# Pair tiles built from triangles of points, a new order in the first two slots, and the squares' low parts on POOL

**Profiler page.** One profiled execution on the slowest core, in us unless ns is written; L12 is line 12 of the kernel. 1 busy time (PEld: TensorE's weight loads), 2 busy tenths in 40 slices (PEclk: granted clock), 3 DMA queues, 4 the chain that ended last, 5 costly groups with the idle time before them and its releaser, 6 DMA issues.

```text
span 578.1 us, 10856 instructions
## 1 busy us (share of the span) xinstructions
PE 550.1 (95%) x3186; PEld 483.1 (84%) x3186; DVE 472.1 (82%) x816; ACT 470.0 (81%) x983; POOL 480.9 (83%) x407
## 2 busy tenths in 40 slices
PE   5788788999999999999999999999999999999998
PEld 3476677878888888988988998898889889889988
DVE  4688888888888898888889888888988888888740
ACT  4698888889888888888888888888888888888740
POOL 6998899899989888889988888898888899888800
PEclk9799999999999999999999999999999999999999
DMA  8999999999899989999999989999999989988210
GB/s 318 331 352 317 326 312 304 306 305 295 267 306 332 307 298 290 279 324 287 288 301 312 303 268 305 315 296 293 313 285 281 325 292 300 295 304 285 52 52 10
DMA packets 66489, 163.78 MB, mean 283 GB/s; under 512 B 10112, under 2 KB 18816, under 8 KB 66432
## 3 DMA queue, kind: packets, MB, share of 16 engines
q1 hardware_dynamic: 66432, 163.09, 88.0%
HBM read 139.98 MB, written 2.10 MB: 246 GB/s over the span
## 4 chain that ended last, share of the span: by engine, by line
PE 71%; ACT 10%; DMA 6%; issue 5%; POOL 4%; DVE 2%; SPq 1%; ACTq 0%; DVEq 0%; POOLq 0%
PE acc L397 12%; PE acc L399 11%; PE acc L398 11%; PE fin L448 6%; PE fin L449 6%; PE fin L450 6%; DMA outs<-w_dram 5%; PE pg L433 5%; PE pg L431 5%; PE pg L432 5%; ACT fh L510 4%; PE turn L409 4%; PE acc L392 2%; POOL fl L761 2%; ACT gh L552 1%
## 5 line engine op out<-in xcount | busy, mean ns | idle before, releaser
L761 POOL TENSOR_TENSOR fl<-fs,fh 128x512 fp32r<-128x512 f32 x192 | 249.7, 1304 | 42.8 <-ACT fh L510 40.1
L397 PE MATMUL acc<-fh,w0h 128*128 128x512 f32 x384 | 160.3, 417 | 15.3 <-ACT x L533 10.1
L756 POOL TENSOR_TENSOR fs<-xr,xs 128x512 f32<-128x512 f32 x128 | 163.0, 1295 | 0.9 <-DMA xr<-xb_dram 0.8
L647 DVE TENSOR_TENSOR fp<-xl,xr 128x512 f32<-128x512 f32 x192 | 133.5, 697 | 31.4 <-ACT xl L517 18.4
L399 PE MATMUL acc<-fl,w0h 128*128 128x512 f32 x384 | 151.9, 395 | 0.0
L398 PE MATMUL acc<-fh,w0l 128*128 128x512 f32 x384 | 151.5, 395 | 0.0
L651 DVE TENSOR_TENSOR fl<-fp,fh 128x512 fp32r<-128x512 f32 x192 | 131.9, 687 | 23.1 <-ACT fh L510 18.2
L510 ACT ACTIVATE fh<-fp 128x512 fp32r<-128x512 f32 x192 | 114.5, 596 | 36.3 <-PE acc L399 30.6
L666 DVE TENSOR_TENSOR gl<-pg,gh 128x320 fp32r<-128x320 f32 x252 | 117.0, 486 | 25.8 <-ACT gh L552 20.6
L510 ACT ACTIVATE fh<-fs 128x512 fp32r<-128x512 f32 x192 | 121.4, 632 | 10.8 <-PE acc L399 8.6
L552 ACT ACTIVATE gh<-pg 128x320 fp32r<-128x320 f32 x252 | 105.5, 439 | 18.4 <-PE pg L433 17.6
(11 more groups left out here) (67 smaller groups left out, 724.0 us busy)
## 6 DMA issues: line engine op xcount, KB each, us to landing
xr<-xb_dram SPq DMA_DIRECT2D x192, 512.0 KB, 5.7
xbd<-xdhl SPq DMA_DIRECT2D x256, 80.0 KB, 4.0
xs<-xa_dram SPq DMA_DIRECT2D x64, 256.0 KB, 4.1
xdr<-xd_dram SPq DMA_DIRECT2D x64, 160.0 KB, 3.9
xp<-xpairs_dram SPq DMA_DIRECT2D x32, 256.0 KB, 4.3
outs<-w_dram SPq DMA_DIRECT2D x9, 256.0 KB, 6.6
out_dram<-outs SPq DMA_DIRECT2D x7, 256.0 KB, 5.8
fs<-w0a_dram SPq DMA_DIRECT2D x1, 256.0 KB, 4.8
```

What stands on the lines that cost most here:

```text
L397: nc.tensor.matmul(acc[:, :], w0h[:, t, :], fh[:, t, :], start=t == 0, stop=False)
L647: nc.vector.tensor_tensor(f_at(t), xl[:, :], xr[:, gi % 2, t, :], ALU.mult).then_inc(prod_dve, 1)
L756: nc.gpsimd.tensor_tensor(f_at(t), xr[:, gi % 2, t, :], xs[:, gi % 2, :], ALU.mult)\
L761: nc.gpsimd.tensor_tensor(fl[:, t, :], f_at(t), fh[:, t, :], ALU.subtract).then_inc(low_pool, 1)
```

**Timings so far.**

| | us |
|---|---|
| median of 3 runs | 582.6 (582.31 to 584.89) |
| the profiled execution, its own time | 579.92 |
| its span in the profile | 578.1 |
| PE busy | 550.1 (95%) |
| PE weight loads busy | 483.1 (84%) |
| DVE busy | 472.1 (82%) |
| ACT busy | 470.0 (81%) |
| POOL busy | 480.9 (83%) |
| bytes moved by DMA | 163.78 MB, mean 283 GB/s |

**Reference program.**

```python
def ref(x, W0, W1):                    # x: B=2048, m=39, D=16
    x0 = x; xk = x; outs = []
    for W in (W0, W1):                 # H = 128 both
        Wr = W.reshape(m, xk.shape[1], 128)
        xk = einsum('bid,bjd,ijh->bhd', x0, xk, Wr)
        outs.append(xk)
    return sum(concatenate(outs, axis=1), axis=-1)
```

**Change tried.** A row of labels now names three points and three more for each partition. The partition's left row is an apex; two of its right tiles hold the other two points of a triangle, so that the pair of those two is a product of two right tiles. Tile 1 is that product: it needs no tile of its own, and five right tiles are loaded for a group in place of six (in parts of 2, 2 and 1). `xdr` gets a second buffer and its load goes out a group earlier. W0's and W1's raw pieces lie in other buffers (`w1r` is new). In the first two slots the order of products, high parts and loads is another. The low part of the squares goes from DVE to POOL, behind the low part of tile 5.

```diff
+PLACE = {0: 0, 2: 1, 3: 2, 4: 3, 5: 4}
+BOTH_RIGHT = 1
+NR = len(PLACE)
+PARTS = (slice(0, 2), slice(2, 4), slice(4, 5))
+PART_OF = {0: 0, BOTH_RIGHT: 0, 2: 0, 3: 1, 4: 1, 5: 2}
+HIGH_FIRST = (0, 1, 2, 3, 4, 5)
-WARM = 10
+WARM = 9
...
+def triples():
+    def point(x, i):
+        return HALF * (i % 3) + x % HALF
+    yield from ((point(x, 0), point(x, 1), point(x, 2)) for x in range(HALF))
+    for x in range(HALF):
+        for y in range(x + 1, HALF):
+            for i in range(3):
+                yield point(x, i), point(y, i), point((x + y) * (HALF + 1) // 2, i + 1)
...
-        xr = sb("xr", [P, 2, NT, GC])
+        xr = sb("xr", [P, 2, NR, GC])
-        xdr = sb("xdr", [P, 2, NQ, MI])
+        xdr = sb("xdr", [P, 2, 2, NQ, MI])
+        w1r = sb("w1r", [P, NW, H])
-        w0a_raw = [fs[:, SBUF_F[4], :].rearrange("p (t h) -> p t h", h=H),
-                   xr[:, 1, NT - 1, :].rearrange("p (t h) -> p t h", h=H)]
+        w0a_raw = [xr[:, 1, NR - 1, :].rearrange("p (t h) -> p t h", h=H),
+                   w1r[:, :, :]]
...
 # sync, a slot of chunk()
                     if more3:
-                        wait_product(sp, g + 1, 0)
                         wait_product(sp, g + 1, 4)
+                        wait_product(sp, g + 1, 2)
                         load_x(j, gi + 3)
                         load_right(j, gi + 3, 0)
...
-                    if not (last and gi + 1 >= CB):
-                        sp.wait_ge(xd_low, g + 2)
-                    if more2:
-                        load_xd(g + 2)
...
+                    if not (last and gi + 1 >= CB):
+                        sp.wait_ge(xd_low, g + 2)
+                    if more3:
+                        load_xd(g + 3)
...
 # scalar, before the first chunk
             high(0, 0, True)
+            high(0, 1, True)
             act.wait_ge(w0_sum, 1)
             nc.scalar.activation(w0h[:, 0:W0_PART, :], w0a_raw[0], COPY).then_inc(w0_high, 1)
-            high(0, 1, True)
             high(0, 2, True)
+            high(0, 3, True)
             high(0, 4, True)
-            high(0, 3, True)
...
 # vector, chunk()
-                    if more:
+                    if more and g:
                         product(j, gi + 1, 0, False)
...
-                    if gi % 2 == 0 and prev:
-                        squares_low(CP * j + gi // 2)
...
 # gpsimd, product()
-                if t == POOL_PROD[0]:
+                if t == BOTH_RIGHT:
+                    left, place = xr[:, gi % 2, PLACE[0], :], PLACE[2]
+                else:
                     pool.wait_ge(xs_in[gi % 2], 16 * nth(j, gi))
-                pool.wait_ge(xr_in[t // 2][gi % 2], 16 * nth(j, gi))
+                    left, place = xs[:, gi % 2, :], PLACE[t]
+                pool.wait_ge(xr_in[PART_OF[t]][gi % 2], 16 * nth(j, gi))
                 if not fresh:
                     wait_low(pool, g - 1, t)
-                nc.gpsimd.tensor_tensor(f_at(t), xr[:, gi % 2, t, :], xs[:, gi % 2, :], ALU.mult)\
-                  .then_inc(prod_pool, 1)
+                nc.gpsimd.tensor_tensor(f_at(t), xr[:, gi % 2, place, :], left, ALU.mult).then_inc(prod_pool, 1)
...
 # gpsimd, chunk()
                     if g:
                         low(g, 5)
+                    if gi % 2 == 0 and g:
+                        wait_low(pool, g, 5)
+                        squares_low(CP * j + gi // 2)
+                        pool.wait_ge(sq_ready, CP * j + gi // 2 + 1)
                     if more:
                         low(g + 1, 1)
                         xd_split(g + 1, gi + 1)
...
-                    if gi == (CB - 1 if second else 5) and not first:
+                    if gi == 5 and not first:
                         first_out(j - 1, not odd)
 
             product(0, 0, 1, True)
             low(0, 1)
-            pool.wait_ge(w0_ready, 1)
             product(0, 0, 4, True)
             low(0, 4)
+            product(0, 1, 1, False)
             low(0, 5)
             xd_split(0, 0)
```

More of the change, by code:

```diff
@@ L21 @@
 TILES = NT + 1
-LOADED = range(NT)
+HALF = M // 3
+PLACE = {0: 0, 2: 1, 3: 2, 4: 3, 5: 4}
[3 more added lines that the diff above has]
+PART_OF = {0: 0, BOTH_RIGHT: 0, 2: 0, 3: 1, 4: 1, 5: 2}
+STARS = (3, 4, 5)
 LEFT = range(18, 30)
@@ L44 @@
 HIGH = (0, 1, 2, 4, 3, 5)
-NU = NT // 2
+HIGH_FIRST = (0, 1, 2, 3, 4, 5)
+NU = len(PARTS)
 W0_PART = 4
@@ L70, in pieces_before, with labels @@
     return min(-(-row // NW), PIECES)
[L73 to L79, removed]
+def triples():
[6 more added lines that the diff above has]
+                yield point(x, i), point(y, i), point((x + y) * (HALF + 1) // 2, i + 1)
+def labels():
+    system = list(triples())
+    whole = {k * len(system) // P for k in range(P)}
+    count = [0] * M
+    rows = []
+    for triple in (system[k] for k in sorted(whole)):
+        apex = min(triple, key=lambda v: (count[v], v))
+        count[apex] += 1
+        rows.append((apex, *(v for v in triple if v != apex)))
+    pairs = [(t[k], t[l]) for n, t in enumerate(system) if n not in whole
+             for k, l in ((0, 1), (0, 2), (1, 2))]
+    pairs += [(i, i) for i in range(M) if i not in LEFT]
+    cap = [len(STARS) * c for c in count]
+    held = {v: [] for v in range(M)}
     def settle(pair, tried):
@@ L98, in pair_slots @@
         assert settle(pair, set())
-    free = {v: [(t, m) for t in LOADED for m in range(v, P, M)] for v in cap}
-    return [(*free[v].pop(), v, i + j - v) for v, got in held.items() for i, j in sorted(got)]
+    out = []
+    for apex, b, c in rows:
+        out.append((apex, b, c, *(sum(held[apex].pop()) - apex for _ in STARS)))
+    return np.array(out)
+def pair_slots(of):
+    for m, row in enumerate(of.tolist()):
+        for t, k in PLACE.items():
+            yield t, m, row[0], row[1 + k]
+        yield BOTH_RIGHT, m, row[1 + PLACE[0]], row[1 + PLACE[2]]
 def left_rows(u):
@@ L170, in build @@
         sq_ready = sem("sq_ready")
-        xd_in = sem("xd_in")
+        xd_in = [sem("xd_in0"), sem("xd_in1")]
         xd_high = sem("xd_high")
@@ L201, in w1_raw @@
         def w1_raw(p):
-            rows = outs[:, :, :].rearrange("p a b -> p (a b)").rearrange("p (n h) -> p n h", h=H)
-            return rows[:, 0:piece(p).stop - piece(p).start, :]
+            return w1r[:, 0:piece(p).stop - piece(p).start, :]
         def tile_n(g, t):
@@ L224, in wait_high @@
         def wait_high(eng, g, t):
-            eng.wait_ge(high_done, nth_of(HIGH, g, t))
+            eng.wait_ge(high_done, nth_of(HIGH if g else HIGH_FIRST, g, t))
         def wait_low(eng, g, t):
@@ L271, in load_right @@
             def load_right(j, gi, u):
-                sp.dma_start(xr[:, gi % 2, 2 * u:2 * u + 2, :], xb[CB * j + gi][:, 2 * u:2 * u + 2, :])\
+                sp.dma_start(xr[:, gi % 2, PARTS[u], :], xb[CB * j + gi][:, PARTS[u], :])\
                   .then_inc(xr_in[u][gi % 2], 16)
@@ L278, in load_xd @@
             def load_xd(g):
-                sp.dma_start(xdr[:, :, :, :], xd[g]).then_inc(xd_in, 16)
+                sp.dma_start(xdr[:, g % 2, :, :, :], xd[g]).then_inc(xd_in[g % 2], 16)
             def w0a_load(k):
@@ L290, in w1_load @@
                     sp.wait_ge(w1_ready_dve, p)
+                else:
+                    sp.wait_ge(w0_ready, 3)
                 sp.dma_start(w1_raw(p), w1[:, piece(p), :]).then_inc(w1_in, 16)
@@ L355, in _ @@
             load_right(0, 1, 0)
+            load_right(0, 1, 1)
             load_xd(0)
-            load_right(0, 1, 1)
+            sp.wait_ge(w0_ready, 1)
+            load_right(0, 1, 2)
             sp.dma_start(idn[:, :], ident).then_inc(ident_in, 16)
-            sp.wait_ge(w0_ready, 3)
-            load_right(0, 1, 2)
-            wait_product(sp, 0, 0)
+            load_xd(1)
             wait_product(sp, 0, 4)
+            wait_product(sp, 0, 2)
             load_x(0, 2)
             load_right(0, 2, 0)
-            sp.wait_ge(xd_low, 1)
-            load_xd(1)
             wait_product(sp, 0, 3)
@@ L370, in _ @@
             load_right(0, 2, 2)
+            sp.wait_ge(xd_low, 1)
+            load_xd(2)
             chunk(0, True, False, False)
@@ L536, in xd_split @@
                 g = CB * j + gi
-                act.wait_ge(xd_in, 16 * (g + 1))
+                act.wait_ge(xd_in[gi % 2], 16 * nth(j, gi))
                 if not fresh:
                     act.wait_ge(xbd_in[gi % 2], 16 * (BQ // 2) * (nth(j, gi) - 1))
-                nc.scalar.activation(xdhl[:, gi % 2, :, :, 0, :], xdr[:, :, :, :], COPY).then_inc(xd_high, 1)
+                nc.scalar.activation(xdhl[:, gi % 2, :, :, 0, :], xdr[:, gi % 2, :, :, :], COPY).then_inc(xd_high, 1)
             def turned_high(g):
@@ L606, in _ @@
             high(0, 0, True)
+            high(0, 1, True)
             act.wait_ge(w0_sum, 1)
             nc.scalar.activation(w0h[:, 0:W0_PART, :], w0a_raw[0], COPY).then_inc(w0_high, 1)
-            high(0, 1, True)
             high(0, 2, True)
+            high(0, 3, True)
             high(0, 4, True)
```

(31 more changed lines are left out.)

**After the run.** The kernel needs nearly the same time, 0.45% less.

The changed kernel took 577.55 us where the kernel before took 580.87 us in the same comparison (medians of 20 runs each; 582.6 was the median of the first three alone). The ratio is 0.9955, 95% interval [0.9933, 0.9977]: 0.2 to 0.7% faster, about 2.6 us.

The account below looks back on a forecast made before the run. TensorE bounds the kernel from 100 us on, so gains lie in the first 100 us: 582.6 - 1.5 (xdr buffer) - 1.5 (traffic) - 1 (order) + 1.5 (squares on POOL), about 580.1 us, range 575.5 to 588.

Parts of the forecast that it names:

- three outcomes: Whole kernel: faster by over 0.5%, chance 0.43; within 0.5%, 0.33; slower by over 0.5%, 0.24.
- The steady part: From 100 us on: TensorE gains nothing; POOL rises to 8.05 of 8.33 us a group, its waits for ScalarE absorbing it.
- The second xdr buffer, 1.5 us: First 100 us: the xdr load goes out a group earlier, which gives back 1.5 us.
- Less traffic ahead of W1, 1.5 us: First 100 us: a tenth less traffic lands W1's pieces 0.7 us sooner, over two pieces 1.5 us.
- The order in the first slots, 1 us: Start: tile 4's product without the w0_ready wait, next product before tile 5's low part; group 1 starts about 1 us earlier.
- The squares' low part on POOL, a charge of 1.5 us: First two chunks: W1's low parts come on top and POOL has no room, so 1.5 us are charged.

**Why the prediction was right, and where a step of it was not.**

The forecast was a small gain, 580.1 us from 582.6 (0.4%), made in the first two chunks alone. The measured ratio is 0.9955, about 2.6 us, and the kernel took 577.55 us against 580.87 in the same comparison. The likeliest of its three outcomes, faster by over 0.5% (0.43), did not come by the ratio, whose 0.45% falls to the second (0.33); the interval, 0.2 to 0.7%, covers both.

**The main cause: in the first two chunks loads reach their users sooner, so ScalarE no longer waits for them, and TensorE waits less for ScalarE.** Before, ScalarE waited 1.54 us for xdr in group 1, just ahead of the x1 copy that TensorE needs, and 6.4 us in seven waits for pieces of W1; after the change both are zero in the profile, and TensorE's waits for the x1 copies between 20 and 170 us fell from 9.0 to 5.0 us. Group 1's x1 copy comes 10.52 us behind group 0's and not 12.65, groups 6 to 17 gain 1.4 us, and group 0 gives 0.7 us back. Three parts of the change were put back, and each time the kernel became slower and ScalarE waited more for DMA. With the old order of the first slots alone the kernel came to 1.0014 of the kernel before, 3.4 us above the changed one, and ScalarE waited 4.75 us for copies of xbd. The single xdr buffer costs 2.3 us (0.9974 of the kernel before against 0.9934 with two, both with the squares' low part on DVE), with a wait of 3.37 us. The traffic of before, as a separate sixth load on top of the single buffer, costs another 4.7 us and brings ScalarE's waits for W1 from 1.9 to 4.3 us; how much of the 4.7 is traffic and how much the separate transfer is not shown.

**The steady part: right.** The prediction said that nothing changes there, although POOL rises from 7.4 to 8.05 us of 8.33 a group. The offset between the two kernels stays between 2.59 and 2.63 us from group 17 to the last; POOL's idle time in front of its low parts, nearly all waits for ScalarE, fell from 18.1 to 2.3 us in 200 us (5.2 us are new in front of the squares), so it paid its new work with idle time that it had.

**The second xdr buffer, 1.5 us: right in kind and near in size.** It was read off the chain of waits (a load of 3.6 us on it). The 1.54 us wait is gone; with the squares on DVE, one buffer in place of two costs 2.3 us (give or take 1.9). The granted clock has a part in that: behind the long wait it was 0.62 from 32 to 36 us, and 1.00 with two buffers, and from group 1's x1 copy to group 2's the kernel with one buffer took 1.25 us more.

**Less traffic ahead of W1, 1.5 us: right in kind; the size rests on one pair of profiles.** Groups 6 to 17 gain 1.4 us, all of it at group 6, where a wait of 1.23 us for a piece of W1 is gone. The reading was that a saturated DMA (a share of 1.00) delays the pieces; the share from 68 to 76 us is now 0.89, and nobody waits for them. With the sixth load put back, groups 2 to 17 lose 2.8 us. The piece of group 6 comes in time even so, and other pieces are waited for.

**The order in the first slots, 1 us: the step whose reason was wrong.** It said that POOL's earlier products would start group 1 about 1 us earlier. They did not: POOL began tile 1's low part of group 1 at 19.79 us, before at 19.82, and group 0 came 0.7 us later. What the new order does is to let the queue of loads go on at 9.9 us, not at 16.1 as in the kernel that has the rest of the change with the old order. DMA then moves 398 GB/s from 10 to 18 us, not 245, and the held loads are all issued by 13.0 us, not by 18.8, ahead of the xbd copies from 20.8 and 21.2 us on; with the old order ScalarE waits 4.75 us for these copies. That is worth about 3.4 us (give or take 2.3) with two xdr buffers (1.0014 against 0.9955). I looked at the engines' queues and not at the queue of the loads.

**The squares' low part on POOL, a charge of 1.5 us: neither confirmed nor refuted.** With it on DVE the ratio is 0.9934, with it on POOL 0.9955: a cost of 1.2 us, give or take 2. In the profiles it costs 1.8 us between groups 5 and 17, in the first two chunks as the prediction had it, and that is hidden by 1.9 us that the kernel with the squares on DVE lost in group 1, where both kernels issue the same instructions.

With a single xdr buffer the squares on POOL cost 4.4 us (1.0049 against 0.9974), more than the charge, and why is open. One execution of that kernel was profiled; it took 592.76 us where the median is 584.52, so it can't speak for the 4.4 us. In it DVE's instruction `w1l<-w1r,w1h`, which reads two tensors of SBUF and took 0.4 to 1.0 us elsewhere, took 5.73 and 6.42 us, the first as long as POOL ran without a pause. The Trainium skill, SBUF — State Buffer, section "SBUF: two separate sides", says that DVE and GpSimd share a port pair as an exclusive lock: of a DVE operation with two SBUF inputs and a GpSimd operation that reads SBUF, the one that starts first has it for its whole instruction, and the other waits. In kind the trace agrees. By that rule the wait ends with one POOL instruction, 1.3 us here, and DVE's lasted over four; in the changed kernel POOL had no pause behind the same instructions either, and they took at most 0.78 us. So the lock alone doesn't explain the 5.73 us.

That the forecast lies so near is in part luck. The parts put back cost 3.4, 2.3 and up to 4.7 us, far more than the 2.6 us of the whole, as each was tried among other neighbours and they lean on each other; and the reason given for one term was wrong. Open is why the kernel with all four parts put back is still 1.0047 of before: the sixth load as its own transfer or the weights' other buffers; neither was tried alone. Its loss arises ahead of group 2, where ScalarE waits 5.4 us for xdr and before 2.8.

**What to carry to other kernels.**

Where the steady part is bound by TensorE, a change to loads can only pay in the ramp: compare one instruction per group across the two traces, and the place where the offset moves tells where to look. One pair isn't enough for its size: two executions of the same instructions lay 1.9 us apart here at group 1. In the ramp, look at the queue of loads first: one load that waits for a semaphore holds all behind it, and with such a wait in the queue the second buffer, the smaller traffic and the squares on POOL together gave nothing here (1.0014 of the kernel before). Read an execution that is far above its kernel's median as a story of that execution, and look whether the same circumstances stand without the effect in another trace.

**What the runs showed of the hardware.**

- A DVE subtraction of 128x256 with both inputs in SBUF took 0.42 to 0.78 us in the changed kernel, each time with POOL working on without a pause for over 5 us. In an execution 8 us above the median, with one xdr buffer and the squares on POOL, the same took 5.73 and 6.42 us, while DVE's subtractions with one input in PSUM stayed at 0.69 us. The cause of the long ones is not shown.
- Where ScalarE had waited 2.58 us or more for DMA in group 1, the granted clock from 32 to 36 us was 0.50 to 0.62 (four kernels); where it had waited 1.54 us or less, 1.00 (three kernels). The distance from group 1's x1 copy to group 2's was 9.2 to 10.1 us in the four and 8.1 to 8.2 us in the three.
- Work added to an engine at 88% (POOL, 177 to 192 of 200 us) cost nothing for 46 groups: its idle time shrank in step.
